# Loading the context in two parts, 160 columns early and 96 behind the x rows

### What is the reference?

```python
def _L0_xattn_ref(queries, keys, values, mask, Wq, Wk, Wv, Wo):
    q = jnp.einsum('bsd,hdk->bhsk', queries, Wq)
    k = jnp.einsum('bsd,hdk->bhsk', keys, Wk)
    v = jnp.einsum('bsd,hdk->bhsk', values, Wv)
    attn = jnp.einsum('bhsk,bhtk->bhst', q, k) / jnp.sqrt(jnp.asarray(DK, q.dtype))
    attn = jnp.where(mask == 0, -jnp.inf, attn)
    p = jax.nn.softmax(attn, axis=-1)
    o = jnp.einsum('bhst,bhtk->bhsk', p, v)
    o = o.transpose(0, 2, 1, 3).reshape(queries.shape[0], queries.shape[1], -1)
    return jnp.einsum('bsd,ed->bse', o, Wo)
...
x = x + _L0_xattn_ref(_layernorm(x, axis=-1), ctx_1024, ctx_1024, mask_SxS2_ik0, L0_xattn_Wq, ...)
x = x + _L0_ffn_ref(_layernorm(x, axis=-1), L0_ffn_W1, L0_ffn_b1, L0_ffn_A1, L0_ffn_B1, L0_ffn_R1, ...)
```

### Which lines change?

The context is loaded in two parts. Columns 0 to 159 keep their place in the queue; columns 160 to 255 are loaded behind the four blocks of x rows and ahead of Wv. The high part of the second piece is a ScalarE copy at unit 1, its low part a GpSimd subtraction at unit 1 (for the first piece both stay at the start, the low part on VectorE). The value products wait for both. Key products cover 154 columns instead of 256.

```diff
--- before.py
+++ after.py
@@ -59,6 +59,8 @@
 A11, A12, S3, A22, S1, S2, S4 = range(7)
 B22, T1, T2, T3, T4 = range(5)
 PIECES = ((0, 2), (2, 4), (4, 6), (6, 7))
+OWN = 160
+CTX_PARTS = (slice(0, OWN), slice(OWN, 256))
 ORDER = (0, 2, 1, 3)
 
 
@@ -109,7 +111,7 @@
 
 PREPARE_HI = {
     0: [("wq", 1), ("wk", 3)],
-    1: [("wq", 2), ("wv", 0), ("wv", 1), ("wv", 2)],
+    1: [("wq", 2), ("ctx", 1), ("wv", 0), ("wv", 1), ("wv", 2)],
     3: [("wv", 3), ("wq", 3), ("lora", 0)],
     4: [("lora", 1)],
     5: [("lora", 2)],
@@ -155,7 +157,7 @@
 }
 POOL = {
     0: [("key1",)],
-    1: [("wv", 0), ("wv", 1)],
+    1: [("ctx", 1), ("wv", 0), ("wv", 1)],
     2: [("wv", 2)],
     3: [("wv", 3)],
     5: [("lora", 1)],
@@ -389,7 +391,7 @@
 
 
         loaded = {n: sem(f"{n}_loaded") for n in
-                  ["ctx", "wk0", "wk1", "wk2", "wk3", "wq0", "wq1", "wq2", "wq3", "wv", "wo", "xT1", "x1", "x1_again", "mask0", "mask1", "ar", "b",
+                  ["ctx", "ctx1", "wk0", "wk1", "wk2", "wk3", "wq0", "wq1", "wq2", "wq3", "wv", "wo", "xT1", "x1", "x1_again", "mask0", "mask1", "ar", "b",
                    "w1_0", "w2_0"]}
         w1_loaded = (sem("w1_loaded0"), sem("w1_loaded1"))
         w2_loaded = (sem("w2_loaded0"), sem("w2_loaded1"))
@@ -494,7 +496,7 @@
             @block.sync
             def _(sp):
                 sp.dma_start(wq_raw[:, 0, LO, :, :], Wq[:, 0, :, :]).then_inc(loaded["wq0"], 16)
-                sp.dma_start(ctx_raw[:, LO, :, :], ctx).then_inc(loaded["ctx"], 16)
+                sp.dma_start(ctx_raw[:, LO, :, 0:OWN], ctx[:, :, 0:OWN]).then_inc(loaded["ctx"], 16)
                 sp.dma_start(wk_raw[:, 0, LO, :, :], Wk[:, 0, :, :]).then_inc(loaded["wk0"], 16)
                 for c in range(C):
                     sp.dma_start(xT_raw[:, LO, c, :], xT[0, :, c, :]).then_inc(xT0_loaded[c], 16)
@@ -504,6 +506,7 @@
                     sp.dma_start(wk_raw[:, g, LO, :, :], Wk[:, g, :, :]).then_inc(loaded[f"wk{g}"], 16)
                     sp.dma_start(wq_raw[:, g, LO, :, :], Wq[:, g, :, :]).then_inc(loaded[f"wq{g}"], 16)
                     sp.dma_start(xrow0[:, g, 0:D], x_rows[0, :, g, :]).then_inc(x0_loaded[g], 16)
+                sp.dma_start(ctx_raw[:, LO, :, OWN:2 * P], ctx[:, :, OWN:2 * P]).then_inc(loaded["ctx1"], 16)
                 sp.dma_start(wv_raw[:, LO, :, :], Wv).then_inc(loaded["wv"], 16)
                 sp.dma_start(ar_raw[:, 0:C, :], AR12[:, 0:C, :]).then_inc(loaded["ar"], 16)
                 sp.dma_start(ar_raw[:, C:C + 2, :], AR12[:, C + FC - 2:C + FC, :]).then_inc(loaded["ar"], 16)
@@ -599,7 +602,7 @@
                 def products(a):
 
                     if a[0] == "K":
-                        return [(wk[:, a[1], i, c, :], ctxT[:, j, c, :]) for c in range(C) for i, j in PARTS], 2 * P
+                        return [(wk[:, a[1], i, c, :], ctxT[:, j, c, 0:KEYS]) for c in range(C) for i, j in PARTS], KEYS
                     if a[0] == "Q":
                         _, t, g = a[:3]
                         return [(wq[:, g, i, c, :], xnT[:, j, c, :]) for c in range(C) for i, j in PARTS], TILE
@@ -663,6 +666,7 @@
                         if a[0] == "Q" and a[2] == 0 and n % len(PARTS) == 0:
                             pe.wait_ge(wlo["xT"], C * a[1] + n // len(PARTS) + 1)
                         if a[0] == "V" and n % len(PARTS) == 0:
+                            pe.wait_ge(wlo["ctx"], 2)
                             pe.wait_ge(wlo["wv"], n // len(PARTS) + 1)
                         if a[0] == "Y" and n % len(PARTS) == 0:
                             pe.wait_ge(lo["PV"], a[1] * G + n // len(PARTS) + 1)
@@ -1068,8 +1072,9 @@
                             t, cols, whole = b_piece(a[1])
                             copy(t[:, cols], b_raw[:, whole]).then_inc(whi["lora"], 1)
                     elif what == "ctx":
-                        act.wait_ge(loaded["ctx"], 16)
-                        copy(ctxT[:, HI, :, :], ctx_raw[:, LO, :, :]).then_inc(whi["ctx"], 1)
+                        act.wait_ge(loaded["ctx1" if a[1] else "ctx"], 16)
+                        cols = CTX_PARTS[a[1]]
+                        copy(ctxT[:, HI, :, cols], ctx_raw[:, LO, :, cols]).then_inc(whi["ctx"], 1)
                     elif what in ("wv", "wo"):
                         w, w_in = (wv, wv_raw) if what == "wv" else (wo, wo_raw)
                         act.wait_ge(loaded[what], 16)
@@ -1251,7 +1256,7 @@
                     nc.scalar.activation(hid(p, block)[:, HI, :], whole(p, block), ACT.Relu).then_inc(h_hi[block], 1)
 
 
-                prepare(("ctx",))
+                prepare(("ctx", 0))
                 prepare(("wk", 0))
                 prepare(("wq", 0))
                 for c in range(C):
@@ -1373,7 +1378,8 @@
                                                 ALU.subtract).then_inc(lo["M"], 1)
                     elif what == "ctx":
                         dve.wait_ge(whi["ctx"], 1)
-                        less(ctxT[:, LO, :, :], ctx_raw[:, LO, :, :], ctxT[:, HI, :, :]).then_inc(wlo["ctx"], 1)
+                        cols = CTX_PARTS[0]
+                        less(ctxT[:, LO, :, cols], ctx_raw[:, LO, :, cols], ctxT[:, HI, :, cols]).then_inc(wlo["ctx"], 1)
                     elif what == "wk":
                         g = a[1]
                         dve.wait_ge(whi["wk"], g + 1)
@@ -1893,6 +1899,11 @@
                         pool.wait_ge(wlo["wq"], g)
                         nc.gpsimd.tensor_tensor(wq[:, g, LO, :, :], wq_raw[:, g, LO, :, :], raw(wq[:, g, HI, :, :]),
                                                 ALU.subtract).then_inc(wlo["wq"], 1)
+                    elif what == "ctx":
+                        cols = CTX_PARTS[1]
+                        pool.wait_ge(whi["ctx"], 2)
+                        nc.gpsimd.tensor_tensor(ctxT[:, LO, :, cols], ctx_raw[:, LO, :, cols],
+                                                raw(ctxT[:, HI, :, cols]), ALU.subtract).then_inc(wlo["ctx"], 1)
                     elif what == "ar":
                         pool.wait_ge(whi["lora"], 1)
                         nc.gpsimd.tensor_tensor(ar[:, :, Q:Q + AR], ar_raw[:, :, :], raw(ar[:, :, 0:AR]),
```

### Where does the old version spend its time?

How to read it: one execution, slowest core, us unless ns; L and a number is a source line. 1 busy time by engine, 2 the same in 40 slices (tenths; PEclk the granted TensorE clock), 3 DMA queues, 4 the chain that set the end, 5 groups by cost and what they waited for, 6 DMA issues and landing times.

```text
span 350.3 us, 6058 instructions; the slowest of 8 cores (348.8 to 350.3 us)
## 1 busy us (share of the span) xinstructions
PE 337.3 (96%) x1945; PEld 292.5 (83%) x1945; DVE 263.4 (75%) x713; ACT 182.3 (52%) x509; POOL 143.7 (41%) x196
## 2 busy tenths in 40 slices
PE   7788999999999999999999999999999999999996
PEld 7677887878888777879779899899998998989884
DVE  4699699998979995469788568386684865856746
ACT  2769899999987898247634223221421333221120
POOL 9148968777764666056231700510603206200000
PEclk9999999999999999999999999999999999999999
DMA  7982707300003003205002000304003021020006
GB/s 130 288 283 54 190 4 254 110 0 0 3 1 122 4 8 114 60 3 179 11 0 60 2 0 14 111 2 124 0 2 123 2 83 43 0 67 0 2 0 240
DMA packets 14703, 23.56 MB, mean 67 GB/s; under 512 B 3568, under 2 KB 5872, under 8 KB 14192
## 3 DMA queue, kind: packets, MB, share of 16 engines
q1 hardware_dynamic: 14672, 23.17, 22.3%
HBM read 20.28 MB, written 2.10 MB: 64 GB/s over the span
## 4 chain that ended last, share of the span: by engine, by line
PE 70%; DVE 11%; ACT 7%; DMA 6%; issue 3%; POOL 2%; SPq 1%; DVEq 0%; POOLq 0%; ACTq 0%
PE banks L919 23%; PE banks L743 21%; PE banks L670 12%; PE banks L914 3%; DVE probs L1531 3%; ACT probs L1150 3%; DMA xT_raw<-xT 3%; DMA b_raw<-Bb 3%; PE banks L770 2%; PE banks L583 2%; PE banks L593 2%; PE banks L714 1%; DVE xnT L1361 1%; DVE xrow L1709 1%; DVE pT L1361 1%
## 5 line engine op out<-in xcount | busy, mean ns | idle before, releaser
L919 PEld LDWEIGHTS banks<-w2s,hid 128*128 128x128 f32 x576 | 76.6, 189 | 2.7
L919 PE MATMUL banks<-w2s,hid 128*128 128x270 f32 x576 | 77.9, 289 | 0.0
L1251 ACT ACTIVATE hid<-hid_raw 128x512 fp32r<-128x512 f32 x32 | 20.2, 632 | 88.8 <-DVE hid_raw L1591 88.8
L1975 POOL TENSOR_TENSOR w_raw<-w_raw 128x256 f32<-128x256 f32 x28 | 24.8, 885 | 100.6 <-DMA w_raw<-Wf 89.6
L1709 DVE TENSOR_TENSOR xrow<-banks,xrow 128x540 f32<-128x540 f32 (+1 forms) x64 | 45.0, 711 | 18.4 <-PE banks L919 17.9
L1150 ACT ACTIVATE probs<-probs,neg_top 128x154 f32<-128x154 f32 x128 | 52.5, 417 | 3.8 <-DVE neg_top L1531 3.7
L743 PE MATMUL banks<-xops,w1s 128*128 128x512 f32 x210 | 53.1, 393 | 0.0
L743 PEld LDWEIGHTS banks<-xops,w1s 128*128 128x128 f32 x210 | 38.3, 188 | 7.4 <-DVE hid_raw L1591 0.3
L1531 DVE CUSTOM_DVE_ANT_0 probs<-banks,bias,rstd 128x154 f32<-128x154 f32 x128 | 40.7, 375 | 3.5 <-ACT probs L1150 1.5
L1929 POOL TENSOR_TENSOR normed<-probs,inv_total 128x512 f32<-128x512 f32 x32 | 33.5, 1048 | 21.2 <-DVE inv_total L1540 20.9
L583 PE MATMUL banks<-keys,qT 128*128 128x308 f32 x128 | 27.3, 322 | 3.5 <-DVE qT L1361 1.4
(11 more groups left out here) (163 smaller groups left out, 617.3 us busy)
## 6 DMA issues: line engine op xcount, KB each, us to landing
w_raw<-Wf SPq DMA_DIRECT2D x16, 512.0 KB, 4.9
out<-xrow SPq DMA_DIRECT2D x8, 256.0 KB, 2.2
wq_raw<-Wq SPq DMA_DIRECT2D x4, 256.0 KB, 9.3
wk_raw<-Wk SPq DMA_DIRECT2D x4, 256.0 KB, 9.6
xT_raw<-xT SPq DMA_DIRECT2D x4, 256.0 KB, 10.3
xrow<-x SPq DMA_DIRECT2D x4, 256.0 KB, 9.5
wv_raw<-Wv SPq DMA_DIRECT2D x1, 1024.0 KB, 12.9
xT_raw<-xT SPq DMA_DIRECT2D x1, 1024.0 KB, 6.6
```

Source lines behind the costliest of these rows:

```text
L919: done = pe.matmul(y_place(p, t, s)[:, half, 0:DZ // 2], rows, w2(p, i, b)[:, cols], start=(i == 0 and m == 0), stop=(i == 1 and m == 2))
L1975: nc.gpsimd.tensor_tensor(own[:, to, :], own[:, one, :], own[:, two_, :], op).then_inc(w1_sums, 1)
```

### What were the times without the change?

| | |
|---|---|
| time, median of 3 runs | 352.4 us (352.08 to 352.51) |
| the profiled execution: its time / span of its slowest core | 352.07 us / 350.3 us |
| TensorE matmuls busy | 337.3 us (96% of the span) |
| TensorE weight loads busy | 292.5 us (83%) |
| VectorE busy | 263.4 us (75%) |
| ScalarE busy | 182.3 us (52%) |
| GpSimd busy | 143.7 us (41%) |
| chain that ended last | PE 70%, DVE 11%, ACT 7%, DMA 6%, issue 3%, POOL 2% |

### Did it help?

Change in run time: +0.23%.

The changed kernel takes 353.52 us (median of 20 runs), the kernel before 352.54 us in the same comparison. The ratio is 1.0023, with a 95% interval of 1.0015 to 1.0031: slower by about 0.8 us, and the interval leaves out 1. The medians are over all runs, while the ratios, and the means over cores further down, leave out the few runs in which the cores of a die were some per cent slower at a lower clock, so a ratio need not be the quotient of its two medians. The profiled execution took 353.86 us, with 352.1 us for its slowest core.

The account below looks back on a forecast made before the run. Loads, then a tight weave of engines, were taken to bind the kernel. 0.5 us off the start against 0.96 us put back, about half absorbed, came close to zero: 352.3 us, range 351.2 to 353.3 us.

Parts of the forecast that it names:

- way to the other side: Short load pieces cost the saved DMA time, whole 0.96 us of GpSimd reaches TensorE: 353.3 us; slower by over 0.2%: 0.29.
- ScalarE and VectorE slack hides roughly half: Behind the normalisation releasing the transposes ahead of the value products, slack absorbs about half of a 0.4 to 0.5 us delay.
- The price of the subtraction: The added GpSimd subtraction of 384 elements per partition takes about 0.96 us, from 2.55 us for two of 512.
- the path through the transposes: GpSimd, busy without a gap, delays the normalisation that releases the transposes ahead of the value products by 0.4 to 0.5 us.
- The forecast's last line: The sum: 0.5 us off the start, 0.96 us put back, about half of that absorbed; close to zero, 352.3 us.
- 0.5 us off the start: At the start, 192 KB fewer ahead of Wk and x save 0.5 to 0.7 us at the good rate; 0.5 taken.
- The narrower key products bring almost nothing: On TensorE, 24 key products take 3.11 us and their weight loads alone 2.93 us, which narrower products do not shrink.
- ScalarE can hide its part: The added ScalarE copy, about 0.5 us, fits in the 1.24 us that ScalarE later waits for the bias table.

### Why was the prediction wrong?

The forecast was 352.3 us, 351.2 to 353.3; the kernel took 353.52 and is slower by 0.23%. The forecast's way to the other side, at 353.3 us, had short load pieces eating the gain at the start and the whole GpSimd subtraction reaching TensorE; the second half of it is what happened, to 0.81 of 0.97 us.

**The main cause: a GpSimd subtraction of 0.97 us placed ahead of the normalisations.** With the change GpSimd subtracts the low part of the 96 late columns at unit 1, in a stretch in which it has no gap, and a normalisation that TensorE waits for comes 0.9 us later. From the first score read to the first value product a core took 20.3 us before and 21.1 us after, and from there on to its end the same 309 us. With the subtraction moved behind that normalisation, and all else of the change kept, the stretch was 20.3 us again and the kernel took 352.86 us beside 352.62 (ratio 0.9999). With the whole context loaded at the front again and the subtraction left at unit 1, it was 21.1 us and 353.81 us (1.0028). On one chip, with narrow key products and the whole load in both kernels, the late preparation alone is worth 350.39 less 349.58, 0.81 us in the mean of all cores.

**The step that failed: "ScalarE and VectorE slack hides roughly half" of the delay.** The forecast let 0.96 us of GpSimd work reach the transposes ahead of the value products, and slack behind them absorb half. The price of the subtraction was right (0.96 us forecast, 0.97 measured), and so was the path through the transposes. But slack was looked for behind the transposes, on engines that TensorE does not wait for there. TensorE has some 0.2 us of room before the transposes; behind them it is busy without a pause through the value products and the next query products (5.73 us, then score, transposes and 3.04 us). So 0.81 of 0.97 us went through to the end. The forecast's last line was not of one piece either. Its text has 0.4 to 0.5 us of delay left after the earlier start, half of it hidden, which makes the kernel 0.2 us slower; its sum halves the whole 0.96 us instead and comes out near zero.

**The second step that failed: "0.5 us off the start".** The forecast took the 192 KB that leave the head of the queue at the rate of the good slices. The context did land earlier: ScalarE's copy of it starts at 6.4 us in the mean of the eight cores of a profiled execution, with the whole load at 6.5 to 7.1. But the copy of the first x piece starts at 10.40 to 10.42 us with the split load (two kernels) and 10.52 to 10.55 with the whole one (three kernels): 0.1 us. On a second chip it is 10.88 against 10.96. In between lies a poor stretch of the transfers that is there with either load: 76 to 106 GB/s on the slowest core before, 51 to 115 GB/s after. 192 KB divided by the rate of the good slices is not what x gains. The short pieces did not bring the loss either: with the subtraction moved, the split load gives 349.21 us in the mean of the cores, and the whole load with the same narrow products 349.58. These 0.37 us (standard error 0.11) are what the split load, the shorter preparation at the start and the late ScalarE copy bring together; how they come about with x only 0.1 us earlier is not shown. The GpSimd work was worth more than twice as much.

**"The narrower key products bring almost nothing": right for their own time, silent on the clock.** Twelve narrow ones take 1.54 us, where twelve wide ones took 1.56 us as part of 24 and 1.67 us alone, since the weight loads take 1.42 us. The Trainium skill, "TensorE: Matmul & The Clock Gate", section "LDWEIGHTS (loading the stationary operand)", has the time of a weight load hang on the 128 columns that are loaded; the trace agrees, as twelve loads take 1.42 us beside narrow products and half of 2.93, 1.46 us, beside wide ones. What the forecast had no term for: with narrow key products alone 45% of the cores had a mean granted clock under 0.9965, against 15%, and the mean span rose by 0.24 us (ratio 1.0012, 0.9999 to 1.0026). On another chip, with the first of the four products wide again, it was 33% against 18% before, and 1.0012 (1.0000 to 1.0023). That the mean granted clock is low on more cores is shown; which of the four products brings it is not, nor how, as TensorE's busy time hardly changes, and the cost in time is at the edge of what was measured.

**What else the forecast had no term for: a VectorE operation beside GpSimd work.** The last operation of VectorE ahead of its first score read makes the bias from the mask. In the profiled execution with narrow key products alone it took 0.98 to 1.50 us on five cores, and exactly these five had a mean granted clock under 0.9965; on the other three, and on all eight cores before, it took 0.74 to 0.75 us. It started at the same time in the mean of the eight cores (19.37 against 19.39 us), but the first score read came 0.23 us later (20.40 against 20.17). On all of these cores the bias operation ends 1.60 to 1.63 us behind the start of a GpSimd subtraction of Wk, 1.27 us long, so what counts is how late that subtraction starts. On the core with the 4.94 us of query products ScalarE waited 2.25 us for them and copied Wk only then, GpSimd waited 1.64 us for that copy, and the bias operation was issued 0.13 us behind GpSimd's start and took 1.50 us. After the change it was long on three cores, and on the slowest it was 0.74 us of the 1.8 us by which that core's span is longer than that of the slowest core before; there Wk had landed late, at a granted clock of 0.998. No run moved that subtraction, so this part is read from one execution of each kernel and not tested.

**"ScalarE can hide its part": right.** Its added copy takes 0.51 us. When the subtraction alone was moved, the copy stayed at unit 1, and the stretch up to the value products was 20.3 us, as if it were not there.

Taken together, in the mean span of the cores on one chip: 0.24 for narrow products, 0.81 for the late preparation, less 0.37 for the split load, makes 0.68 us, with a standard error of some 0.15 (worked out from those of the means). The medians of the slowest core differ by 0.98 us, and the ratio of 1.0023 is 0.8 us. These are different measures, so the parts come near the whole but are not shown to make it up. The VectorE operation beside GpSimd is no further part: where it grew, it is inside these means.

### What carries over to other kernels?

An operation taken off a start-up load has to be put somewhere, and its price is what the receiving engine's next customer loses: look for the first idle gap of that engine behind the new place, and for what is released before the gap. Here 1 us of GpSimd work cost 0.8 us in the stretch ahead of the value products, and nothing when it was placed behind the normalisation that they need, on the same engine. When slack is to hide a delay, it must be slack on the engine that the delay reaches first, not on those behind it. And bytes divided by the best rate overstate what their removal brings to the loads behind them: 0.5 us by that sum, 0.1 us in the traces.

### What did the runs show of the hardware that was not expected?

A VectorE subtraction with both inputs in SBUF takes much longer beside GpSimd work. The timeline of core 6 after the change:

```profile
44.14 1.03 POOL L1940 TENSOR_TENSOR normed<-probs,inv_total 128x512 f32<-128x512 f32 x1
...
44.17 1.55 DVE L1366 TENSOR_TENSOR wq<-wq_raw,wq 128x512 fp32r<-128x512 f32 x1
```

In the kernel before it took 0.68 us on core 2, where GpSimd was idle meanwhile:

```profile
44.24 0.68 DVE L1361 TENSOR_TENSOR wq<-wq_raw,wq 128x512 fp32r<-128x512 f32 x1
```

After the change it took 1.55: the 1.0 us until 45.17, when the GpSimd operation ends, and about 0.55 behind it. On other cores it took up to 1.88 us. The Trainium skill, "SBUF — State Buffer", section "Who interferes with whom", says that a VectorE instruction with two SBUF inputs contends with a GpSimd instruction that reads SBUF, and that the loser waits for the whole of the other; the trace agrees, in these numbers. This one shows no cost, since VectorE waits 1.10 us for TensorE a few operations on. The bias operation ahead of the first score read does: it was 0.74 us longer beside a GpSimd subtraction on the slowest core after the change, and nothing hid that. Moving work on GpSimd, or what releases it, also moves these stalls.

The half-clock stretches at the start are the other surprise: a core whose TensorE was busy for 0.65 of the 3 us from 8 to 11 us, waiting for its weights, ran most of the next 6 us at half clock, and cores with a mean granted clock under 0.9925 were 2 us longer than those at full clock. Not all of that is the clock: late loads delay such a core and leave its TensorE idle as well. With the subtraction moved, two such cores needed 10.6 us from the copy of x to the first score read, a core at full clock whose x landed in one go as theirs did 9.2, and some 0.7 us of these 1.4 were the longer bias operation.
